# Product-key stages in one unrolled block, with the turns between sequences in slots of the ring

### What is the reference?

```python
def _L1_ffn_ref(x, W_in, keys_a, keys_b, u_shared, expert_v, W_out, ln_w, ln_b):
    D, H, K, S = (128, 8, 16, 64)
    HD = D // H
    h = (x @ W_in.T).reshape(B, T, H, HD)
    scores_a = jnp.einsum('bthd,hsd->bths', h, keys_a)
    scores_b = jnp.einsum('bthd,hsd->bths', h, keys_b)
    top_a_s, top_a_i = jax.lax.top_k(scores_a, K)
    top_b_s, top_b_i = jax.lax.top_k(scores_b, K)
    prod_s = top_a_s[..., :, None] + top_b_s[..., None, :]
    ...
    top_scores, top_pos = jax.lax.top_k(prod_s_flat, K)
    ...
    top_weights = jax.nn.softmax(top_scores, axis=-1)
    sel_v = expert_v[top_expert_idx]
    activation = jax.nn.sigmoid(jnp.einsum('bthd,d->bth', h, u_shared))[..., None]
    weighted_v = jnp.einsum('bthk,bthkd->bthd', top_weights, sel_v)
    merged = (activation * weighted_v).reshape(B, T, Dm)
    proj = merged @ W_out.T
    ...
    return (proj - mu) * jax.lax.rsqrt(var + LN_EPS) * ln_w + ln_b
...
x = x + 0.5 * _L1_ffn_ref(_layernorm(x, axis=-1), ...)
x = x + _L1_attn_ref(_layernorm(x, axis=-1), ...)
x = x + 0.5 * _L1_ffn_ref(_layernorm(x, axis=-1), ...)
```

### What was edited?

The loop and its blocks go: one block runs the slots of all eight sequences, from -128 to 1048, unrolled. `split_t` and the gate get two buffers. The split of the next sequence is turned in slots 115, 118, 121 and 124, one tile at a time through the one side bank, and VectorE makes all four copies. The mixed rows are turned back in slot 81 of the same ring and slot 13 of the next, through the same bank. The moments and the norm of the sequence after the next stand in slots 116 and 120. Tiles of the search come every 21 slots, not every 24, and the steps of a tile are moved. `merged` lies in a weight that is no longer needed, and `merged_t` in `xn_t`.

```diff
-        split_t = sb("split_t", [P, PK_HEADS, SEQ], BF16)
-        gate = sb("gate", [P, TILES, PK_HEADS])
+        gate = sb("gate", [P, 2, TILES, PK_HEADS])
+        split_t = sb("split_t", [P, 2, PK_HEADS, SEQ], BF16)
...
-        FIRST_TILE, PER_TILE, TILE_STEPS, HALF_AT = 21, 24, 32, (0, 9)
+        TURN_X, H_T, H_TOK, GATE, BACK_1, TURN_MERGED, PROJECT = 1, 4, 7, 10, 13, 16, 19
+        NEXT_GATE, OUT_NORM, SCALE, SHIFT, ADD = 14, 20, 22, 23, 24
+        PART_0, REST_0, PART_1, REST_1, COPIES = 9, 11, 14, 17, 19
+        FIRST_TILE, PER_TILE, TILE_STEPS, HALF_AT = 23, 21, 32, (0, 9)
+        CANDIDATES, HEADS_AT, LAST_HEADS_AT = 16, (28, 29, 30), (23, 24, 26)
+        BACK_0 = FIRST_TILE + 2 * PER_TILE + 16
+        LAST_TILE_END = FIRST_TILE + (TILES - 1) * PER_TILE + LAST_HEADS_AT[2]
+        OFFSET = LAST_TILE_END + 1
+        TURN_SPLIT = [OFFSET + 2 + 3 * t for t in range(TILES)]
+        MOMENTS, NORM = 116, 120
...
+            for p in range(-SLOTS, ALL + TAIL):
+                seq, s = divmod(p, SLOTS)
+                yield (p, s, seq if 0 <= seq < SEQS else None, seq + 1 if seq + 1 < SEQS else None,
+                       seq - 1 if seq >= 1 else None, seq + 2 if seq + 2 < SEQS else None)
...
-        def turned_split(t):
-            return banks[SPLIT_BANK + t].bitcast(BF16).rearrange("p (h q) -> p h q", q=P)
+        turned_split = banks[SIDE_BANK].bitcast(BF16).rearrange("p (h q) -> p h q", q=P)
...
+                    if b is not None and s == BACK_1:
+                        back(b, 1)
+                    if seq is not None and s == BACK_0:
+                        back(seq, 0)
...
+                    for t in range(TILES):
+                        if s == TURN_SPLIT[t]:
+                            dve.wait_ge(split_turned, TILES * a + t + 1)
+                            nc.vector.tensor_copy(split_t[:, a % 2, :, t * P:(t + 1) * P],
+                                                  turned_split).then_inc(split_kept, 1)
...
+                    for t in range(TILES):
+                        if s == TURN_SPLIT[t]:
+                            if t == 0:
+                                pe.wait_ge(scores_used, 2 * TILES * (a + 1))
+                                pe.wait_ge(offset_ready, a + 1)
+                                pe.wait_ge(rest_ready, 2 * (a + 1))
+                                pe.wait_ge(copies_ready, a + 1)
+                            else:
+                                pe.wait_ge(split_kept, TILES * a + t)
                             for h in range(PK_HEADS):
-                                last = nc.tensor.transpose(bank[:, h * P:(h + 1) * P], split[:, t, h, :],
+                                last = nc.tensor.transpose(turned_split[:, h, :], split[:, t, h, :],
                                                            w["ident_bf"])
                             last.then_inc(split_turned, 1)
-                    if main:
-                        turn_back(1)
...
-        sequence(-1, behind=False, main=False)
-        sequence(0, behind=False)
-        with nc.Fori(1, SEQS - 1) as seq:
-            sequence(seq)
-        sequence(SEQS - 1, ahead=False)
-        sequence(SEQS, main=False, ahead=False)
```

More of the change, by code:

```diff
@@ L1350, in peer_stage @@
         gate_exp = sb("gate_exp", [P, TILES, PK_HEADS])
-        next_gate = sb("next_gate", [P, TILES, PK_HEADS])
-        split_t = sb("split_t", [P, PK_HEADS, SEQ], BF16)
-        gate = sb("gate", [P, TILES, PK_HEADS])
+        gate = sb("gate", [P, 2, TILES, PK_HEADS])
+        split_t = sb("split_t", [P, 2, PK_HEADS, SEQ], BF16)
         RING = 8
@@ L1362, in peer_stage @@
         factor = sb("factor", [P, TILES, PK_HEADS])
-        merged, merged_t = h_tok, h_t
+        merged = w["V"][:, 0:TILES, :].rearrange("p t (h d) -> p t h d", h=PK_HEADS)
+        merged_t = xn_t
         proj = mixed[:, 0, :].rearrange("p (t c) -> p t c", t=TILES)
@@ L1398, in peer_stage @@
         back_ready = stage.sem("back_ready")
+        back_used = stage.sem("back_used")
+        split_kept = stage.sem("split_kept")
+        added = stage.sem("added")
         merged_turned = stage.sem("merged_turned")
@@ L1410, in peer_stage @@
         MIX_BANK, SIDE_BANK = 2 * DEPTH, 2 * DEPTH + 1
-        BACK_BANK, SPLIT_BANK = 0, GROUPS
         LAST_B = TOPK - 1
         LAST_A = sum(ROW_LEN) - 1
+        ALL = SEQS * SLOTS
         def pair(p):
-            q, k = divmod(p, PAIRS_PER_QUAD)
+            q, k = divmod(p % SLOTS, PAIRS_PER_QUAD)
             g, c = divmod(q, CHUNKS)
@@ L1423, in pair_banks, with last_quad_mixed, group_mixed, each_slot @@
             return psum[:, 2 * (p % DEPTH):2 * (p % DEPTH) + 2, :]
[L1425 to L1438, removed]
-        FIRST_TILE, PER_TILE, TILE_STEPS, HALF_AT = 21, 24, 32, (0, 9)
[L1440 to L1443, removed]
+        def last_quad_mixed(p):
+            done = p - MIX_LAG + 1
+            return done // PAIRS_PER_QUAD - 1 if 0 < done <= ALL and done % PAIRS_PER_QUAD == 0 else None
+        def group_mixed(p):
+            q = last_quad_mixed(p)
+            return q // CHUNKS if q is not None and q % CHUNKS == CHUNKS - 1 else None
+        TURN_X, H_T, H_TOK, GATE, BACK_1, TURN_MERGED, PROJECT = 1, 4, 7, 10, 13, 16, 19
[8 more added lines that the diff above has]
+        MOMENTS, NORM = 116, 120
+        assert TURN_SPLIT[-1] < SLOTS - DEPTH
+        TAIL = ADD + 1
+        def each_slot():
+            for p in range(-SLOTS, ALL + TAIL):
+                seq, s = divmod(p, SLOTS)
+                yield (p, s, seq if 0 <= seq < SEQS else None, seq + 1 if seq + 1 < SEQS else None,
+                       seq - 1 if seq >= 1 else None, seq + 2 if seq + 2 < SEQS else None)
         def tile_steps(s):
@@ new lines, in masker, with masked_by @@
+        def masker(p):
+            seq, at = divmod(p, SLOTS)
+            busy = FIRST_TILE <= at < LAST_TILE_END
+            pattern = MASKERS_LAST if seq == SEQS - 1 else MASKERS_BUSY if busy else MASKERS
+            return pattern[at % len(pattern)]
+        counts = {who: [0] for who in "DAP"}
+        for p in range(ALL):
+            for who in "DAP":
+                counts[who].append(counts[who][-1] + (masker(p) == who))
+        def masked_by(who, n):
+            return counts[who][n]
@@ L1800, in _ @@
                         if s == H_T:
-                            pe.wait_ge(xn_t_ready, 1)
+                            pe.wait_ge(xn_t_ready, a + 1)
                             nc.tensor.matmul(banks[SIDE_BANK], w["W_in_t"], xn_t[:], start=True,
@@ L1804, in _ @@
                         if s == H_TOK:
-                            pe.wait_ge(h_kept, 1)
+                            pe.wait_ge(h_kept, 2 * a + 1)
                             by_tile(banks[SIDE_BANK],
@@ L1809, in _ @@
                         if s == GATE:
-                            pe.wait_ge(h_kept, 2)
+                            pe.wait_ge(h_kept, 2 * a + 2)
                             by_tile(banks[SIDE_BANK],
@@ L1813, in _ @@
                                 .then_inc(gate_in_ready, 1)
-                        for t, at in tile_steps(s):
-                            if at in HALF_AT:
-                                key_scores(t, HALF_AT.index(at))
-                    assert all(masker(SLOTS - 1 - k) != "A" for k in range(LOWER_LAG))
-                    if main:
-                        for q in range(QUADS - MIX_LAG // PAIRS_PER_QUAD, QUADS):
-                            mix(q)
-                    def turn_back(g):
-                        pe.wait_ge(mixed_kept, g + 1)
-                        for t in range(TILES):
-                            last = nc.tensor.transpose(banks[BACK_BANK + g][:, t * P:(t + 1) * P],
-                                                       mixed[:, g, t * P:(t + 1) * P], w["ident"])
-                        last.then_inc(back_ready, 1)
@@ L1830, in _ @@
-                    if main:
-                        turn_back(0)
-                    if ahead:
-                        pe.wait_ge(offset_ready, 1)
-                        pe.wait_ge(rest_ready, 2)
-                        pe.wait_ge(copies_ready, 1)
-                        for t in range(TILES):
-                            bank = banks[SPLIT_BANK + t].bitcast(BF16)
+                    if b is not None:
+                        if s == BACK_1:
+                            if a is not None:
+                                pe.wait_ge(gate_exp_ready, a + 1)
+                            elif seq is not None:
+                                pe.wait_ge(split_kept, TILES * SEQS)
+                            else:
+                                pe.wait_ge(back_used, GROUPS * b + 1)
+                            turn_back(b, 1)
+                        if s == TURN_MERGED:
+                            pe.wait_ge(back_used, GROUPS * (b + 1))
+                            turned(lambda t: merged[:, t, :, :].rearrange("p h d -> p (h d)"))\
```

(138 more changed lines are left out.)

578 lines of the change are left out of this document (286 added, 292 removed).

### Where does the old version spend its time?

The page is one execution under the profiler, slowest core; times in us unless marked ns, Lnnn a source line. Parts: engine busy times, 40 slices in busy tenths (PEclk is TensorE's granted clock), DMA queues, the critical chain, the costliest instruction groups (busy, mean ns, idle before and its releaser), DMA issues. The chain is left out here.

```text
span 5399.1 us, 78929 instructions
## 1 busy us (share of the span) xinstructions
PE 4655.3 (86%) x26284; PEld 1789.5 (33%) x26548; DVE 3428.1 (63%) x11708; ACT 3552.8 (66%) x5403; POOL 2567.5 (48%) x1706
## 2 busy tenths in 40 slices
PE   5889999997858888888988799999588888889887
PEld 3545555554522222222222144444222222222221
DVE  4756666665666766676767733333577766767677
ACT  2246666663229888888988733333298888889887
POOL 1143345541118558656856410000185586567564
PEclk9989999998979999999999978878699999999999
DMA  2000000000000000000000000000000000000000
GB/s 56 0 5 1 1 1 1 1 1 1 0 1 1 1 1 1 1 1 1 1 1 1 1 1 1 1 1 1 1 1 1 1 1 1 1 1 1 1 1 16
DMA packets 19121, 15.45 MB, mean 3 GB/s; under 512 B 6864, under 2 KB 17040, under 8 KB 18704
## 3 DMA queue, kind: packets, MB, share of 16 engines
q1 hardware_dynamic: 14160, 7.45, 0.5%
q10 hardware_dynamic: 4544, 2.73, 0.2%
HBM read 8.08 MB, written 2.10 MB: 2 GB/s over the span
## 5 line engine op out<-in xcount | busy, mean ns | idle before, releaser
L1852 ACT ACTIVATE peer_a_weight<-psum 128x1024 f32<-128x1024 f32 x1024 | 993.5, 1033 | 129.6 <-PE psum L1721 124.2
L1852 ACT ACTIVATE peer_b_weight<-psum 128x1024 f32<-128x1024 f32 x1024 | 993.6, 1033 | 128.0 <-PE psum L1721 122.6
L1608 DVE SCALAR_TENSOR_TENSOR peer_a_weight<-psum,peer_a_weight 128x1024 f32<-128x1024 f32 x574 | 688.9, 1218 | 389.6 <-ACT peer_a_weight L1852 387.5
L1608 DVE SCALAR_TENSOR_TENSOR peer_b_weight<-psum,peer_b_weight 128x1024 f32<-128x1024 f32 x574 | 688.8, 1218 | 388.5 <-ACT peer_b_weight L1852 386.3
L1721 PE MATMUL psum<-peer_a_split_t,table 128*128 128x512 bf16 x1923 | 565.9, 390 | 119.8 <-DVE peer_a_weight L1608 56.5
L1721 PE MATMUL psum<-peer_b_split_t,table 128*128 128x512 bf16 x1923 | 567.2, 390 | 117.9 <-DVE peer_b_weight L1608 54.9
L1686 POOL TENSOR_SCALAR peer_b_mask<-peer_b_weight 128x1024 bf16<-128x1024 f32 x184 | 509.2, 2768 | 167.4 <-ACT peer_b_weight L1852 157.3
L1686 POOL TENSOR_SCALAR peer_a_mask<-peer_a_weight 128x1024 bf16<-128x1024 f32 x184 | 509.2, 2767 | 167.3 <-ACT peer_a_weight L1852 157.2
L1743 PE MATMUL psum<-peer_a_weight,w_expert 128*32 128x512 f32 x4096 | 549.6, 612 | 10.0 <-DVE peer_a_weight L1608 9.3
L1743 PE MATMUL psum<-peer_b_weight,w_expert 128*32 128x512 f32 x4096 | 548.8, 611 | 10.0 <-DVE peer_b_weight L1608 9.3
L944 ACT ACTIVATE att_probs<-psum,att_neg_max 128x128 f32<-128x128 f32 (+3 forms) x512 | 270.9, 529 | 331.0 <-DVE att_neg_max L690 330.3
(11 more groups left out here) (390 smaller groups left out, 7408.7 us busy)
## 6 DMA issues: line engine op xcount, KB each, us to landing
out<-x_all SPq DMA_DIRECT2D x1, 2048.0 KB, 8.7
w_V<-in_V ACTq DMA_DIRECT2D x1, 512.0 KB, 9.0
w_att_Wv<-in_att_Wv ACTq DMA_DIRECT2D x1, 512.0 KB, 7.5
w_K<-in_K SPq DMA_DIRECT2D x1, 512.0 KB, 7.2
w_keys_diag<-in_keys_diag ACTq DMA_DIRECT2D x1, 512.0 KB, 7.8
w_att_Wo<-in_att_Wo SPq DMA_DIRECT2D x1, 512.0 KB, 10.5
wq_t<-in_att_Wq_t ACTq DMA_DIRECT2D x1, 512.0 KB, 10.4
w_expert<-in_expert SPq DMA_DIRECT2D x1, 512.0 KB, 8.7
```

The lines of the kernel that those rows point to most:

```text
L1608: nc.vector.scalar_tensor_tensor(e, pair_banks(s), 0.0, e, ALU.is_ge, ALU.mult).then_inc(dve_weight, 1)
L1852: nc.scalar.activation(weight[:, p % RING, :, :], pair_banks(p), ACT.Exp).then_inc(ready, 1)
```

### How fast was the old version?

| | before |
|---|---|
| median of 3 runs | 5422.38 us (5416.4 to 5438.72) |
| profiled execution, its own time | 5401.13 us |
| its span | 5399.1 us |
| TensorE matmuls busy (PE) | 4655.3 us, 86% |
| ScalarE busy (ACT) | 3552.8 us, 66% |
| VectorE busy (DVE) | 3428.1 us, 63% |
| GpSimd busy (POOL) | 2567.5 us, 48% |
| mean granted clock of TensorE | 0.934 |

### What happened to the run time?

Change in run time: -1.7%.

The kernel after took 5335.93 us (median of 4 runs, 5327.26 to 5337.24), the kernel before 5422.27 (5416.4 to 5438.72, with one run more): a ratio of 0.9832, 95% interval 0.9811 to 0.9853.

The account below looks back on a forecast made before the run. ScalarE's exponentials were taken to pace the rings (159.27 us busy of 173.00), TensorE close behind. From 5422, 173 us of holes go and 64 come back: 5313; predicted 5312 us, between 5265 and 5365.

Parts of the forecast that it names:

- both kinds of hole: Stops in ScalarE's exponentials between sequences, second stage: 9.03 us in the first turn, 12.92 in the next, over the back edge.
- The holes: Turns of both product-key stages: one stop of 9.0 us and six of 12.9 per stage, 173 us in two, can go.
- The give-back: Inside the rings, where the turn's work moves: 4.6 us a turn over 14 turns, 64 us lost again.
- 3 us of TensorE's transposes: In the ring: transposes of split (1.95 us) and mixed (twice 0.66) on nearly full TensorE, about 3 us a turn.
- 1.5 us of stalls: In the ring: split_t's copies and offset arithmetic on VectorE, transposes waiting for copies through one bank, 1.5 us a turn.
- its way to the other side: Mid-ring: VectorE or GpSimd falls behind, TensorE waits, 15 us a turn instead of 4.6, about 5460 us; chance of slower 0.03.

### Why the prediction held, and which of its terms were off

The kernel got 86.3 us faster (5422.27 to 5335.93) because the product-key rings no longer run dry when one sequence gives way to the next: ScalarE's exponentials go on over the turn, where they had stopped for 9 to 13 us. The two stages lost 93.3 us between their first and last exponential, and the first sequence's preparation took 7.3 us more. The prediction took ScalarE as the engine that paces a ring; afterwards TensorE is busy as long (162.73 us of 183.00, ScalarE 161.63), and which of the two paces it isn't shown.

- **Two costs of the turn, each isolated.** The prediction read both kinds of hole, 9.0 us at a plain turn and 12.9 at one with the loop's back edge. Taking only the loop out of the kernel before, with the turns left between blocks, shortened the stages by 41.0 us: 4 us a back edge, at ten back edges. Putting only the block ends back into the kernel after cost 51.4 us: 3.7 us a turn. The two sum to 92.4 of the 93.3 us.
- **Moving the turn's work is not a gain by itself.** With blocks but no loop, a stage is 1460.8 us with the turn's work between the rings and 1460.3 with it in slots. The moves pay because they let the ring run on.
- **The holes were oversized.** The prediction's sum took six long holes and one short in each stage, 173 us. There are five and two, 166.6 us: the turn that leaves the loop is a short one.
- **The give-back was undersized: 64 us forecast, 73.3 in the rings.** The term was 3 us of TensorE's transposes and 1.5 us of stalls a turn. The stall is larger: without the arithmetic of the threshold's offset, 11 of its 12 steps left out, the stages are 36.0 us shorter, 2.6 us a turn. It stands in slots 112 to 119 of the 128, and VectorE is full there, busy for 10.26 of 10.60 us; the chain holds up the masks, the masks hold up the sums, and the sums the exponentials. It isn't only that TensorE has the transposes ahead of the sums: with the transposes two slots later, the sums themselves waited 2.48 us for a mask, and the stages got 27.7 us longer, in part because the next sequence's sums then waited for the last copy of split_t. What the transposes cost by themselves was not isolated. So TensorE waiting for a full VectorE, which the prediction named as its way to the other side at 15 us a turn, did come, as about half of some 5 us a turn. In the last sequence, which prepares nothing, each stage lost 2 us.
- **TensorE's clock has a part that the prediction didn't price.** In the kernel after, slots 112 to 119 took 12.8 us in the five rings in which the granted clock stayed at 1.00, and 14.2 to 14.3 in the nine in which it was 0.88 there; the stop of TensorE ahead of the transposes, 2.0 us, is the same in both, and by the end of the ring 0.8 to 0.9 us of the difference is left. Without the offset's arithmetic these slots took 10.8 us, at 1.00 in all fourteen rings. The block ends cost by the clock too: with a block for each sequence slots 0 to 7 took 14.3 to 14.8 us at 0.88 to 0.92, and 13.2 in the one ring of twelve at 1.00.
- **A cost was left out:** the four transposes of the first sequence go through one bank, with no ring to hide them, 7.3 us in two stages. The three misses, 6.4 less gain in the holes, 9.3 more given back and 7.3 here, are the 23 us between the forecast of 5313 by its sum and the measured time.
- **A condition that the prediction didn't see.** The change also ends GpSimd's masks at slot 111, not 118. With the old window the kernel after took 5371.22 us, 40.6 us longer in its stages: GpSimd's multiplication then lies beside the offset chain, and a VectorE subtraction of 0.21 us took 2.14. In the kernel before, the new window alone moved nothing (ratio 1.0014, 0.9996 to 1.0032). So the window is no gain by itself, but without it nearly half of the stages' 93.3 us is lost.

What stays open: what causes the other half of the give-back, and what decides in which rings TensorE's clock falls. Where that half lies the traces show (mean of sequences 1 to 5): slots 24 to 39 took 23.8 us for 22.1 before, slots 88 to 95 12.2 for 10.8. In one ring of each trace VectorE was busy for 18.62 us in the first of these stretches, 14.84 before, and for 10.69 in the second, 6.54 before; that this is the cause is not shown.

### What carries over to other kernels?

Size a hole at a turn by the engine that paces the loop, from its last to its next instruction, and price its parts apart: the loop's back edge, the end of the block, the work between. When that work moves into the loop, look at which engine is full in the slots that receive it; a chain of tiny dependent steps on it can cost most of its length (here 2.1 us of 2.6, and more where TensorE's clock then fell). Check also what GpSimd does in those slots.

### What did the runs show of the hardware?

- A loop's back edge cost 4 us each time it was taken: the hole was 12.92 us with the loop and 8.90 without, with four instruction packets arriving and TensorE waiting 6.2 us for nothing that the profile shows. The Trainium skill, in Advanced Engine Details and Errata, section Control Flow Timing, gives about 51 ns for a branch and 108 ns for a compare and branch; no run here shows a branch alone, and the measured 4 us of the whole back edge are far above either figure, so the measurement decides.
- A VectorE operation with two SBUF inputs waited for GpSimd's, in the kernel after with GpSimd's masks up to slot 118 again: started at 4419.51, 0.04 us after GpSimd's multiplication, it ended at 4421.65, 0.06 us after it. The Trainium skill, in SBUF — State Buffer, section SBUF: two separate sides, says that the two engines share a port pair as an exclusive lock for the whole instruction, also a VectorE operation with two SBUF inputs against a GpSimd operation that reads SBUF; this trace agrees for the multiplication, in all fourteen rings (2.14 to 2.15 us). Beside GpSimd's compare, though, which also reads SBUF (4416.62 to 4419.39), only VectorE's first two-input step took longer, 0.60 us; those behind it, such as that of 0.19 us at 4418.57, were not held, so there the measurement differs from the sentence.
- TensorE's granted clock fell after short stops, in some rings and not in others with the same stop. In one ring of the kernel after TensorE stood for 2.00 us, issued eight transposes at 4578.77, and had a granted clock of 0.50, its lower level of 1.2 GHz, from 4579.30 to 4582.60: four matmuls of the sums took 1.88 us, in a ring at 1.00 1.17.
